# Swapping the engines of two PSUM evictions in both attention stages of a transformer block on eight Trainium2 cores

**Trace summary.** One profiled execution on the slowest core, in us unless ns is written; L12 is line 12 of the kernel. 1 busy time (PEld: TensorE's weight loads), 2 busy tenths in 40 slices (PEclk: granted clock), 3 DMA queues, 4 the chain that ended last, 5 costly groups with the idle time before them and its releaser, 6 DMA issues.

```text
span 15781.3 us, 104150 instructions; the slowest of 8 cores (15745.7 to 15781.3 us)
## 1 busy us (share of the span) xinstructions
PE 6571.2 (42%) x29008; PEld 2864.7 (18%) x29008; DVE 4267.6 (27%) x5612; ACT 3222.5 (20%) x6624; POOL 321.2 (2%) x608
## 2 busy tenths in 40 slices
PE   3333333233346632346623333333234565233555
PEld 0122222111112210112202222220011222011122
DVE  3322222343221134221132222223522111432211
ACT  0233333102300002310013333330132100033000
POOL 0000000000000000000000000000000000000000
PEclk6555555565567865558755555556555777555677
DMA  3000000100011200002220000001000122000113
GB/s 102 0 1 0 0 1 0 46 6 0 1 19 34 55 14 0 1 11 39 36 73 0 0 1 0 1 22 30 0 1 3 30 34 52 3 0 3 22 34 76
DMA packets 118391, 295.48 MB, mean 19 GB/s; under 512 B 34754, under 2 KB 47298, under 8 KB 104386
## 3 DMA queue, kind: packets, MB, share of 16 engines
q0 software_dynamic: 86864, 162.67, 6.6%
q1 hardware_dynamic: 30964, 126.15, 2.3%
HBM read 414.65 MB, written 35.18 MB: 29 GB/s over the span
## 4 chain that ended last, share of the span: by engine, by line
PE 39%; DVE 23%; ACT 20%; issue 11%; DMA 4%; ACTq 1%; DVEq 1%; SPq 0%; POOLq 0%; POOL 0%
PE ps_a L114 15%; DVE s_statc L114 7%; PE ps_sc L114 7%; PE ps_pt L114 6%; PE ps_b L114 6%; PE ps_cx L114 5%; ACT paO_b L114 4%; ACT ptO_b L114 4%; ACT s_statc L114 3%; DVE s_xb L114 2%; ACT pa_b0L L114 1%; ACT pa_b1L L114 1%; DVE rbuf_b0L L112 1%; DVE rbuf_b1L L112 1%; ACT pt_b1L L114 1%
## 5 line engine op out<-in xcount | busy, mean ns | idle before, releaser
L114 PE MATMUL ps_pt<-s_idn,paO_b 128*128 128x128 bf16 x4352 | 687.5, 303 | 1943.4 <-ACT ptO_b L114 1943.4
L114 DVE TENSOR_REDUCE s_statc<-ps_sc 128x1 f32<-128x640 f32 (+15 forms) x1024 | 1040.8, 1016 | 866.8 <-PE ps_pt L114 803.7
L114 ACT ACTIVATE paO_b<-ps_sc,s_statc,s_onecol_f 128x128 bf16<-128x128 f32 (+15 forms) x512 | 643.9, 1258 | 2207.2 <-DVE s_statc L114 2207.2
L114 PE MATMUL ps_cx<-ptO_b,ckvTM_b 128*128 128x128 bf16 x4352 | 545.4, 306 | 745.0 <-ACT ptO_b L114 644.2
L114 ACT CAST ptO_b<-ps_pt 128x512 bf16<-128x512 f32 (+3 forms) x1280 | 668.2, 522 | 815.8 <-PE ps_pt L114 775.9
L114 PEld LDWEIGHTS ps_pt<-s_idn,paO_b 128*128 128x128 bf16 x4352 | 430.3, 133 | 2187.0 <-issue 2180.2
L114 PE MATMUL ps_a<-nn_b1L,w1s_b1L 128*128 128x512 bf16 x1408 | 479.2, 502 | 517.1 <-DVE h1b_b1L L114 341.5
L114 PE MATMUL ps_a<-nn_b0L,w1s_b0L 128*128 128x512 bf16 x1408 | 474.2, 497 | 519.5 <-DVE h1b_b0L L114 340.9
L114 DVE CAST ctxT_b<-ps_cx 128x128 bf16<-128x128 f32 x512 | 149.3, 292 | 1775.3 <-PE ps_cx L114 1335.5
L114 PE MATMUL ps_sc<-ckvT_b,qlT_b 128*128 128x512 bf16 (+3 forms) x1280 | 563.8, 563 | 141.4 <-ACT paO_b L114 109.0
L114 DVE TENSOR_SCALAR paO_b<-paO_b,s_statc 128x128 bf16<-128x128 bf16 (+15 forms) x512 | 257.6, 503 | 1240.5 <-ACT s_statc L114 1240.5
(11 more groups left out here) (233 smaller groups left out, 8985.2 us busy)
## 6 DMA issues: line engine op xcount, KB each, us to landing
u_wms<-wmodh SPq DMA_DIRECT2D x8, 3072.0 KB, 12.5
w1s_b0L<-w1a POOLq DMA_DIRECT2D x88, 256.0 KB, 4.4
w1s_b0L<-w1g POOLq DMA_DIRECT2D x88, 256.0 KB, 5.1
w2s_b0L<-w2b POOLq DMA_DIRECT2D x32, 704.0 KB, 6.4
w1s_b1L<-w1a POOLq DMA_DIRECT2D x88, 256.0 KB, 4.4
w1s_b1L<-w1g POOLq DMA_DIRECT2D x88, 256.0 KB, 5.1
w2s_b1L<-w2b POOLq DMA_DIRECT2D x32, 704.0 KB, 7.1
s_xb<-xT SPq DMA_DIRECT2D x16, 1024.0 KB, 14.5
```

The source lines that it names most:

```text
L114: fn = lambda e, m=method, a=args, k=kwargs: getattr(e, m)(*a, **k)
```

**Old kernel.**

| quantity | value |
|---|---|
| time, median of 3 runs | 15796.01 us (15792.65 to 15838.4) |
| profiled execution, time and span of its slowest core | 15782.96 us and 15781.3 us |
| spans of the 8 cores | 15745.7 to 15781.3 us |
| mean granted TensorE clock, by core | 0.605 to 0.608 of full speed |
| busy: PE, PEld, DVE, ACT, POOL | 42%, 18%, 27%, 20%, 2% |
| chain that ended last, by engine | PE 39%, DVE 23%, ACT 20%, issue 11%, DMA 4% |

**Task.**

```python
# MLA: c_kv [T, 128], ql [16 heads, T, 128]
scores = einsum('bhtl,bsl->bhts', ql, c_kv) / sqrt(HS)
scores = where(tril, scores, -inf)
attn = softmax(scores, axis=-1)
ctx = einsum('bhts,bsl->bhtl', attn, c_kv)
...
# local attention: 4 windows of 512 tokens, each sees itself and the one before
sim = einsum('bhwid,bhwjd->bhwij', bq, bk)
sim = where(mask, -finfo.max, sim)
attn = softmax(sim, axis=-1)
out = einsum('bhwij,bhwjd->bhwid', attn, bv)
```

**Change tried.** In both `flush_prev` functions the copy of the transposed probabilities out of `ps_pt` moves from ScalarE to VectorE, and the copy of the context out of `ps_cx` moves from VectorE to ScalarE. The counters that later operations wait for follow.

```diff
@@ MLA, flush_prev @@
-                        pr.op("scalar", "copy", ptO[:, 128 * j0:128 * (j0 + jn)],
-                              ps_pt[:, 0:128 * jn], wait=[Tc.at()], inc=[Cc])
-                        guard["ps_pt"] = (Cc, Cc.n)
-                    pt_c = Cc.at()
+                        pr.op("vector", "tensor_copy", ptO[:, 128 * j0:128 * (j0 + jn)],
+                              ps_pt[:, 0:128 * jn], wait=[Tc.at()], inc=[V])
+                        guard["ps_pt"] = (V, V.n)
+                    pt_c = V.at()
...
-                    pr.op("vector", "tensor_copy",
+                    pr.op("scalar", "copy",
                           ctxT[:, (h % 2) * T + 128 * ti:(h % 2) * T + 128 * (ti + 1)],
-                          ps_cx[:, :], wait=[Tc.at()], inc=[V])
-                    guard["ps_cx"] = (V, V.n)
+                          ps_cx[:, :], wait=[Tc.at()], inc=[Cc])
+                    guard["ps_cx"] = (Cc, Cc.n)
...
-                    ctx_v = V.at()
+                    ctx_v = Cc.at()
@@ local attention, flush_prev @@
-                                pr.op("scalar", "copy",
+                                pr.op("vector", "tensor_copy",
                                       pt2[:, 1024 * hh + 128 * j0:
                                           1024 * hh + 128 * (j0 + jn)],
-                                      ps_pt[:, 0:128 * jn], wait=[Tc.at()], inc=[Cc])
-                                guard["ps_pt"] = (Cc, Cc.n)
-                        pt_c = Cc.at()
+                                      ps_pt[:, 0:128 * jn], wait=[Tc.at()], inc=[V])
+                                guard["ps_pt"] = (V, V.n)
+                        pt_c = V.at()
...
-                        pr.op("vector", "tensor_copy",
+                        pr.op("scalar", "copy",
                               oTb[:, cc * T + 512 * w + 128 * qi:
                                   cc * T + 512 * w + 128 * (qi + 1)],
-                              ps_cx[:, :], wait=[Tc.at()], inc=[V])
-                        guard["ps_cx"] = (V, V.n)
+                              ps_cx[:, :], wait=[Tc.at()], inc=[Cc])
+                        guard["ps_cx"] = (Cc, Cc.n)
...
-                    loc_v = V.at()
+                    loc_v = Cc.at()
```

**Outcome.** Slower: a run takes 5.0% more time than it did.

| | time, median | range | ratio to the kernel before, 95% interval |
|---|---|---|---|
| before | 15794.33 us (8 runs) | 15789.15 to 15838.4 | |
| changed | 16591.12 us (8 runs) | 16560.77 to 16630.5 | 1.0497 [1.0483, 1.0512] |

The change makes the kernel 797 us slower. All cores move together: their spans in the profiled execution lie between 16521.9 and 16582.0 us, their mean granted clocks between 0.598 and 0.602.

A forecast was written before the change was run, and what follows sets the result against it. The prediction took one serial chain through both attention stages to bound the kernel, no engine being full. Its terms, 330 + 258 + 170 + 70 = 828 us, on 15796 us gave 16624 us; it predicted 16625 us, range 16520 to 16730.

The forecast's parts named there:

- One serial chain, not a full engine, sets the time: Both attention stages: scores, maximum, exponential, reciprocal, copies, transposes, context products, next scores in series set the time; PE 42% busy.
- The scaling comes onto the path: VectorE, tiles followed by a flush: copies queue behind the scaling, adding 330 us in MLA and 258 us in local attention.
- The copies get slower by 170 us: Copies out of ps_pt: 586 ns on ScalarE become 692 on VectorE for 128x512, 170 us with the narrower ones.
- Longer waits between the copies, 70 us: Copies of a flush: wait about 0.91 us on VectorE against 0.88 on ScalarE, 0.03 us for each of 2176 copies.
- No further term in the sum: Whole kernel: the added time was summed as 330 + 258 + 170 + 70 = 828 us, with nothing else.
- the four terms: Scaling in MLA 330 us, scaling in local attention 258, slower copies 170, longer waits between copies 70.
- The context copy ran beside the next scores and frees nothing on the path: Copy out of ps_cx, leaving VectorE: it overlapped the next scores, so no time was credited for its move.
- The strongest way to the other side: Copies run in VectorE's idle time during exponentials, one 0.69 us copy less per 696 flushes, about 15316 us; faster 0.02.

**Why the prediction was right.**

The forecast was 16625 us, 829 us above the median of 15796 us that it started from, in a range from 16520 to 16730; the kernel took 16591.12 us, 797 us more. The main cause of the loss is the order in VectorE's in-order stream: the copies out of PSUM now stand behind the scaling of the newer tile, which waits for ScalarE's reciprocal, and with them the transposes, the context products and the next scores wait. With the scaling put behind the copies, and the copies started no earlier than the reciprocal, the same engines did the same work in 16086.17 us, 505 us less; and with the copies left on ScalarE but made to wait for the scaling, the kernel before rose by 627 us.

- *One serial chain, not a full engine, sets the time.* Right. TensorE's idle time before the transposes and the context products rose by 778 us, from 4396.8 to 5175.0, and the time by 797; no engine is busy for more than 39% of the span.
- *The scaling comes onto the path, 0.74 us for an MLA tile and 1.04 us for a local one, 588 us in all.* Right. Between the end of the reciprocal and the start of the first copy the traces have, on average, 0.089 us before and 0.822 us after over the 448 MLA tiles with a flush, and 0.087 and 1.136 us over the 248 local ones: 0.73 and 1.05 us more, which is 328 + 260 = 588 us.
- *The copies get slower by 170 us.* Right: 586 ns became 692 for 128x512, and all 2176 copies together went from 1049.9 to 1223.1 us of busy time, 173 us more. From 128 to 512 columns a copy grows by 400 ns on VectorE (292 to 692) and by 320 on ScalarE (266 to 586), so VectorE loses more the wider the copy is. The Trainium skill, "VectorE: DVE Perf Modes", section "Why PSUM operands drop a tier", says that an operand in PSUM limits which of VectorE's faster modes can be used, and that with fp32 there only the basic rate is left. The trace agrees: the copy takes 400 ns / 384 = 1.04 ns for a further column, the scaling (bf16 in SBUF, 254 ns for 128 columns and 753 for 2048) 0.26 ns.
- *Longer waits between the copies, 70 us.* Too large: they grew by 50 us, from 1041.9 to 1091.4. The 0.03 us for each copy are in the trace (0.91 against 0.88), but the sum counted all 2176 copies, and only 1408 of them follow another copy of the same flush; what stands ahead of a flush's first copy was already priced with the scaling.
- *No further term in the sum.* Not quite right. The sum left out the wait ahead of the exponential, which became shorter: from the start of the maximum to the end of the reciprocal a tile takes 0.058 us less in MLA and 0.054 us less in local attention, 37 us over 660 tiles. That comes from the context copy's move, since with that copy back on VectorE the interval was as long as before. With it the sum is 588 + 173 + 50 - 37 = 774 us, against 778 us more of idle time on TensorE. The 828 us forecast by the four terms were thus 54 us too many; that the forecast of the loss is off by only 32 us is a little luck, since some 20 us of the 797 lie outside these waits and were in no term.
- *The context copy ran beside the next scores and frees nothing on the path.* Right as to the copy itself: on neither engine does it hold up the next step. But its move is not free: with the context copy back on VectorE and only the other copies moved, TensorE's idle time was 50 us less than in the changed kernel, 80 less ahead of the context products, whose first one then waits for one counter rather than two, and 30 more ahead of the transposes, where the exponential has its further wait again. The prediction had no such terms.
- *The strongest way to the other side: copies in VectorE's idle time while ScalarE takes the exponentials.* The mechanism is real, and the reason for giving it little chance was right: the scaling stood ahead of the copies in the stream. With the copies ahead of the scaling and free to start, the kernel took 14342.49 us, 1458 less than the kernel before. The price put on it, one copy off the path for each flush (15316 us), was too small by 970 us, because not one copy but the whole row of transposes, copies and context products moves beside the exponentials.

**What to carry to other kernels.**

Before an operation is moved to another engine, look up what stands ahead of it in that engine's stream and what that waits for: here the place in the order cost more than three times as much as the slower copies (588 against 173 us), and the same copies on the same engine, put ahead of the scaling, turned a loss of 5% into a gain of 9%. An engine's low busy share (27% for VectorE before) says nothing on that. To price such a move, read the interval from the releasing instruction to the moved one, before and after, in a timeline of one tile, and multiply by the tiles.

**What the runs showed of the hardware.**

Waiting for a further counter has a price, even where that counter has long been reached. In the kernel before, the first context product started 0.144 us after the last copy in the 36 flushes where it has one wait, and after a median of 0.255 us in the 732 where it has two. With the context copy back on VectorE, all 768 have one wait and start after 0.145 to 0.147 us. The exponential started a median of 0.150 us after the maximum where it has no wait for TensorE (the first three tiles of a head or of a local attention) and 0.205 us where it has one (660 tiles); in the changed kernel, where ScalarE has waited for TensorE already, the median is 0.151 us over all tiles. Over the flushes of this kernel, the first came to 80 us and the second to some 30 to 37 us. The trace shows each wait as an instruction of its own on the engine's sequencer, and the split is the same in every kernel traced here that has both cases, whichever engine makes the copies. So it is the number of waits that costs, and not the engine that copies.
